# Projections of the first attention at head 11, semaphores cleared during the up projections, eight eviction buffers

## The chip, the cores and the metric

The kernel is one program on all 8 cores of a Trainium2 chip, one launch. Each core produces one batch element of the output. The metric is device time in microseconds of the slowest core. The engines of a core are TensorE (PE), VectorE (DVE), ScalarE (ACT), GpSimd (POOL) and SyncE (SP), which issues every DMA here. They run in parallel and are ordered by semaphores alone.

## The reference, cut to what matters

The input `x` is (8, 256, 128) and the context has the same shape. Four layers follow one another, each a cross-attention and a feed-forward block, with a layer norm ahead of each. The change touches the first layer only:

```python
q = x @ Wq.T; k = context @ Wk.T; v = context @ Wv.T      # 16 heads of 8
att = softmax(einsum('bhqd,bhkd->bhqk', q, k) * scale); o = einsum('bhqk,bhkd->bhqd', att, v)
x = x + o @ Wo.T + bo
# feed-forward 0: 32 experts, 4 per token by a gate, with a capacity, and one shared expert
w, idx = _gate(xf, wg)
h = silu(xe @ w1[e]) * (xe @ w3[e]);  out = (h @ w2[e]) * w
x = x + y + silu(xf @ sw1) * (xf @ sw3) @ sw2
```

The capacity of an expert counts over all batches, so every core has to know the gates of all 2048 tokens.

## The kernel before, in words

Every core runs the first attention for all eight batches (`attention_all`, its own batch first), because the routing needs all tokens. Everything behind it is done for its own 256 tokens alone, as two halves of 128.

**The first attention.** `step(b)` runs over the 16 heads of batch b. At each head TensorE computes transposed scores (L477) for the exponential (ACT L696) and, four heads ahead of them (`LAG`), plain scores (L454) from which DVE takes the row maximum (L760). The operands are stacks: q and k are each split into three bf16 parts which, repeated, lie in 48 rows per head in `c.qs` and `c.ks` (two buffers, u = b % 2). For a batch the way to the stacks is long. `norm.tensor` turns the normalised tokens (L235), ACT copies them (L242), `project_qk` multiplies by Wq and Wk (L422, L423), ACT copies the result (`take_qk`, L657), GpSimd splits it (`split_qk`, five operations of lines L901 and L906), SP writes the parts to DRAM (`write_parts`, L372) and reads them back in stacked order (`load_stacks`, L385 and L388). SP may overwrite a half of the stacks only when the scores of the batch that used that buffer have passed head 8 or head 16. TensorE waits for the stacks of b+1 at heads 4 and 12 of step b. The names that end in `_AT` say at which head an item stands in TensorE's and ACT's lists. GpSimd has a list of its own per step: the row maxima of a half of the heads (`split_max`), the values (`take_v`), `split_qk`, `normalise` of a later batch (L218) and `add_bias` (L948). One PSUM bank (`AUX`) holds in turn the projections, the turned tokens and the turned maxima (`turn_max`, L461), which is why each of them waits for the copy of the one ahead of it. During every step SP also issues a piece of the weights of the feed-forward block.

**The up projections** of feed-forward 0 are 33 units (32 experts and the shared one). TensorE computes two products (L1338), ACT evicts both (L1369, L1370), and GpSimd multiplies them (`gate`, L1467). DVE meanwhile ranks the gates (`vector_route`) and then makes the masks of the second attention (`vector_masks`, L1151). At its end GpSimd clears the semaphores of the first attention and raises `cleared`, for which TensorE, ACT and DVE wait.

**The down projections** of feed-forward 0 (L1523) are 17 items per half, two experts each, in four PSUM banks. DVE adds the odd items and the last one to `x` (L1566, L1571). ACT evicts the even ones with the gate as scale (`weigh_down`, L1535) into `scaled_out`, which has two buffers, and GpSimd adds them up (`pool_sum`, L1547 and L1549; `pool_total`, L1555). `finish` adds both sums; the second attention begins behind it. The lists of all engines from here on are written out by hand. The table-like lines in `own_stages` are these lists.

## Time and profile before

| | us |
|---|---|
| median of 3 timed executions | 394.19 (393.11 to 395.23) |
| the profiled execution, its own time | 397.84 |
| span of its slowest core (core 6) | 396.1 |
| spans of the eight cores | 388.2 to 396.1 |
| PE, DVE, ACT, POOL busy on core 6 | 354.7, 253.0, 251.2, 155.2 |

Times in rows are microseconds from the start of a core's span; L numbers are lines of the kernel before. A row of the timeline has start, duration, engine, line, operation, output and input with their shapes, the number of merged records, and in brackets the idle time ahead of it with what ended it.

### The profile page before, as it was taken

The numbers are of one execution on the slowest core, as the hardware profiler recorded it, in microseconds if no ns is written. First come the engines' busy times: TensorE is split into PE (matmuls) and PEld (weight loads), VectorE is DVE, ScalarE is ACT, GpSimd is POOL, SyncE is SP. The second block draws the span as 40 slices with busy tenths as digits, with TensorE's granted clock in tenths as the row PEclk, the third lists the DMA queues.
The fourth block names the chain that finished last, engine by engine and source line by source line (L and its number), as shares of the span: only waits on it lengthen the run. The fifth ranks groups of instructions, "written<-read, shape, count | busy, mean of one in ns | idle before, by whom it ended". The sixth has DMA issues, their size and how long they took to land.

```text
span 396.1 us, 9108 instructions; the slowest of 8 cores (388.2 to 396.1 us)
## 1 busy us (share of the span) xinstructions
PE 354.7 (90%) x3235; PEld 264.0 (67%) x3235; DVE 253.0 (64%) x803; ACT 251.2 (63%) x588; POOL 155.2 (39%) x333
## 2 busy tenths in 40 slices
PE   3878999998999799989879999899897799999995
PEld 1655665665665364668668756799654467999995
DVE  6587588876788488457946876467776964331122
ACT  3387687886788487549565456532573387786461
POOL 7658476563552132356998770131112111000000
PEclk9699999999999699999999999999999999999999
DMA  4365635455543956032020296120500000000000
GB/s 130 115 152 134 161 120 163 125 158 133 180 136 97 316 150 258 2 81 52 10 72 2 97 373 237 42 54 2 214 2 2 0 3 2 2 2 0 9 2 8
DMA packets 39941, 37.60 MB, mean 95 GB/s; under 512 B 3749, under 2 KB 36952, under 8 KB 38872
## 3 DMA queue, kind: packets, MB, share of 16 engines
q1 hardware_dynamic: 39896, 37.01, 31.7%
q8 instruction: 26, 0.43, 0.5%
q14 instruction: 19, 0.16, 0.1%
HBM read 29.78 MB, written 7.21 MB: 93 GB/s over the span
## 4 chain that ended last, share of the span: by engine, by line
PE 48%; POOL 15%; DVE 14%; issue 6%; ACT 6%; DMA 6%; SPq 3%; POOLq 0%; DVEq 0%; ACTq 0%
PE bank L2279 11%; PE bank L2332 9%; DVE a_nmax L760 5%; PE bank L491 4%; DMA ks<-a_k_dram 4%; DVE h_nmax L1873 3%; PE bank L477 3%; POOL f_pooled L1549 2%; POOL a_rest L906 2%; PE bank L1970 2%; PE bank L454 2%; PE bank L1338 2%; PE bank L1942 2%; SPq L372 2%; POOL a_parts L901 2%
## 5 line engine op out<-in xcount | busy, mean ns | idle before, releaser
L760 DVE TENSOR_REDUCE a_nmax<-bank 128x2 f32<-128x512 f32 x128 | 82.5, 687 | 32.4 <-PE bank L454 31.9
L696 ACT ACTIVATE a_probs<-bank 128x512 f32<-128x512 f32 x128 | 71.0, 605 | 21.1 <-PE bank L477 20.2
L454 PE MATMUL bank<-ks,qs 96*128 96x256 bf16 x256 | 50.1, 278 | 5.6 <-DMA ks<-a_k_dram 5.0
L477 PE MATMUL bank<-qs,ks 128*128 128x256 bf16 x256 | 49.9, 277 | 2.2 <-ACT qs L664 1.5
L2279 PE MATMUL bank<-xnT,expert_weights 128*128 128x128 f32 x384 | 47.6, 277 | 1.6 <-issue 1.6
L2279 PEld LDWEIGHTS bank<-xnT,expert_weights 128*128 128x128 f32 x384 | 44.9, 192 | 2.4 <-issue 2.0
L491 PE MATMUL bank<-a_probs,vaug 128*32 128x256 f32 x512 | 35.1, 393 | 1.8 <-ACT a_probs L696 1.7
L1873 DVE TENSOR_REDUCE h_nmax<-bank 128x2 f32<-128x512 f32 (+1 forms) x48 | 29.6, 641 | 9.0 <-PE bank L1859 6.2
L477 PEld LDWEIGHTS bank<-qs,ks 128*128 128x128 bf16 x256 | 21.2, 98 | 19.8 <-issue 8.6
L454 PEld LDWEIGHTS bank<-ks,qs 96*128 96x128 bf16 x256 | 22.7, 99 | 14.4 <-DMA ks<-a_k_dram 5.8
L1338 PE MATMUL bank<-xnT,expert_weights 128*128 128x256 f32 x132 | 31.5, 386 | 0.8 <-ACT ctxT L1370 0.8
L1953 ACT ACTIVATE own_probs<-bank 128x512 f32<-128x512 f32 (+1 forms) x48 | 25.3, 560 | 7.7 <-PE bank L1942 6.8
L1467 POOL TENSOR_TENSOR expert_weights<-ctxT 128x256 f32<-128x256 f32 x33 | 24.1, 753 | 13.4 <-ACT ctxT L1370 13.1
L1338 PEld LDWEIGHTS bank<-xnT,expert_weights 128*128 128x128 f32 x132 | 23.9, 190 | 6.6 <-ACT ctxT L1370 2.8
L901 POOL TENSOR_SCALAR a_nparts<-a_nmax 128x16 bf16<-128x16 f32 x16 | 3.4, 214 | 52.2 <-DVE a_nmax L760 52.1
L491 PEld LDWEIGHTS bank<-a_probs,vaug 128*32 128x32 f32 x512 | 13.6, 110 | 15.0 <-issue 5.9
L1716 POOL TENSOR_SCALAR h_wide<-h_st 128x1 f32<-128x1 f32 x14 | 2.7, 190 | 52.0 <-DVE h_st L1710 51.8
L664 ACT ACTIVATE qs<-bank 32x512 bf16<-32x512 bf16 x32 | 18.6, 584 | 6.0 <-PE bank L461 5.5
L2297 ACT ACTIVATE ctxT<-bank,f_b 128x128 f32<-128x128 f32 x68 | 18.7, 398 | 5.8 <-PE bank L2332 4.4
L2297 ACT ACTIVATE xnT<-bank,f_b 128x128 f32<-128x128 f32 x60 | 16.3, 394 | 9.3 <-PE bank L2332 4.8
L1369 ACT ACTIVATE ctxT<-bank 128x256 f32<-128x256 f32 x33 | 12.9, 392 | 12.8 <-PE bank L1338 6.8
L2332 PE MATMUL bank<-expert_weights,ctxT 128*128 128x128 f32 x164 | 20.9, 276 | 0.0
(346 smaller groups left out, 745.2 us busy)
## 6 DMA issues: line engine op xcount, KB each, us to landing
expert_weights<-in_f_weights SPq DMA_DIRECT2D x8, 1024.0 KB, 10.5
expert_weights<-in_f_weights SPq DMA_DIRECT2D x8, 792.0 KB, 6.8
ks<-a_k_dram SPq DMA_DIRECT2D x32, 96.0 KB, 4.2
expert_weights<-in_f_weights SPq DMA_DIRECT2D x4, 768.0 KB, 11.6
qs<-a_q_dram SPq DMA_DIRECT2D x14, 192.0 KB, 3.6
a_k_dram<-a_parts SPq DMA_DIRECT2D x8, 192.0 KB, 2.2
a_q_dram<-a_parts SPq DMA_DIRECT2D x7, 192.0 KB, 2.2
ks<-a_k_dram SPq DMA_DIRECT2D x6, 192.0 KB, 3.1
```

Source lines behind the costliest of these rows:

```text
L454: i = pe.matmul(bank[:, t * S:(t + 1) * S], q[:, t * P:(t + 1) * P], k, start=True, stop=True)
L477: i = pe.matmul(bank[:, t * S:(t + 1) * S], k[:, t * P:(t + 1) * P], q, start=True, stop=True)
L491: i = pe.matmul(c.psum[PVB][32 * j:32 * j + 32, columns], c.vaug[:, u, t, h, :], probs[:, h % (2 * QUARTER), t * S:(t + 1) * S], start=(t ...
L696: act.activation(probs[:, h % (2 * QUARTER), :], c.psum[SCB[(H * b + h) % len(SCB)]][:, :], ACT.Exp, scale=SCALE).then_inc(exp_done, 1)
L760: dve.tensor_reduce(nmax[:, h // 8, :, h % 8], c.psum[MAXB[h % 2]][:, :].rearrange("p (t k) -> p t k", t=2), AXX, ALU.max, negate=True).th ...
L1338: i = pe.matmul(self.bank(n)[:, k * self.COLUMNS:(k + 1) * self.COLUMNS], self.w[:, n, k * P:(k + 1) * P], self.c.xnT[:, 0:self.COLUMNS], ...
L1467: pool.tensor_tensor(self.hidden[:, n, :], self.act_out[:, n % self.SLOTS, :], self.linear[:, n % self.SLOTS, :], ALU.mult).then_inc(self. ...
L1873: dve.tensor_reduce(h.nmax[:, g // 4, g % 4 * 2:g % 4 * 2 + 2], bank[:, 0:2 * width].rearrange("p (h k) -> p h k", h=2), AXX, ALU.max, neg ...
L1953: act.activation(own.probs[:, nth % 4, 0:width], own.score_turns.bank(self.turn_of(t, g))[:, 0:width], ACT.Exp, scale=self.SCALE).then_inc ...
L2279: i = pe.matmul(bank[:, b * P:(b + 1) * P], self.w[:, e, b, :], h.xnT, start=True, stop=True)
L2297: i = act.activation(self.hidden[nth % self.RING][:, k * P:(k + 1) * P], bank[:, k * P:(k + 1) * P], ACT.Gelu, bias=self.b1[:, e, k:k + 1])
L2332: ins = pe.matmul(bank[:, 0:D], self.hidden[nth % self.RING][:, i * P:(i + 1) * P], self.w[:, e, self.UP + i, :], start=(i == 0), stop=(i ...
```

## The change

It has three parts.

1. In the first attention the projections move from head 3 to head 11 and belong to the batch three ahead (`AHEAD`) instead of two; the turning of normalised tokens and its copy move from head 11 to head 3. In step 0 the projections of batch 2 stay at head 3 and those of batch 3 are added at head 11. In GpSimd's list `normalise` and `add_bias` now stand ahead of `split_max(b + 1, 0)` and `split_qk` behind it.
2. GpSimd clears the first attention's semaphores behind gate 18 of the up projections instead of behind the last gate and the finished routing.
3. In the down phase `scaled_out` becomes eight buffers, six of them in an area of `ctxT` that the up projections used, so the third eviction waits for the last gate. `nparts` of the two halves is cleared behind the first `add_bias`, and the masks of the third attention behind the second one, instead of ahead of the first sum. ACT's small Exp, which pulls in that function's table, moves from ahead of the first eviction to behind the first two stack copies of the second attention.

```diff
@@ -308,14 +308,14 @@
-        WEIGH_AT, QK_AT, LAST_HEADS_AT, TURN_O_AT, LAST_MAX_AT, OUT_AT, NORM_AT, HEADS_AT, MAX_AT = 1, 3, 3, 7, 6, 11, 11, 15, 13
-
-        TAKE_QK_AT, LAST_PV_AT, TAKE_LAST_MAX_AT, TAKE_O_AT, PV_AT, COPY_NORM_AT, TAKE_MAX_AT = 3, 0, 6, 9, 9, 13, 13
+        WEIGH_AT, NORM_AT, LAST_HEADS_AT, TURN_O_AT, LAST_MAX_AT, OUT_AT, QK_AT, HEADS_AT, MAX_AT = 1, 3, 3, 7, 6, 11, 11, 15, 13
+
+        COPY_NORM_AT, LAST_PV_AT, TAKE_LAST_MAX_AT, TAKE_O_AT, PV_AT, TAKE_QK_AT, TAKE_MAX_AT = 3, 0, 6, 9, 9, 13, 13
...
         FIRST_WARM, SPLIT_WARM = 4, 2
-        PREPARED = 4
+        PREPARED, AHEAD = 4, 3
         FIRST_TURN_AT, FIRST_SCORE_AT = 7, 10
@@ -522,7 +522,7 @@
             def step(b):
-                u, first, last, ends = b % 2, b == 0, b + 2 >= B, b + 1 == B
+                u, first, ends = b % 2, b == 0, b + 1 == B
                 if b == 1:
@@ -542,27 +542,32 @@
                         project_v(len(V_AFTER) + LATE_V_AT.index(h))
-                    if h == QK_AT and not last:
+                    if h == NORM_AT and b + AHEAD < B:
                         pe.wait_ge(mT_read, 4 * b + 2)
-                        project_qk(b + 2)
+                        if first:
+                            project_qk(AHEAD - 1)
+                        else:
+                            norm.tensor(pe, c.xn, b + AHEAD, AUX, norm.normed, 1)
                     if h == LAST_HEADS_AT and not first:
...
-                        if last:
+                        if first:
+                            pe.wait_ge(qk_read, AHEAD - 1)
+                        elif b + AHEAD < B:
+                            pe.wait_ge(norm.copied, b + AHEAD + 1)
+                        else:
                             pe.wait_ge(mT_read, 4 * b + 2)
-                        else:
-                            pe.wait_ge(qk_read, b + 2)
                         turn_max(b, 1)
...
                         project_out(b - 1)
-                    if h == NORM_AT and b + PREPARED < B:
+                    if h == QK_AT and b + AHEAD < B:
                         pe.wait_ge(mT_read, 4 * b + 4)
-                        norm.tensor(pe, c.xn, b + PREPARED, AUX, norm.normed, 1)
+                        project_qk(b + AHEAD)
                     if h == HEADS_AT:
@@ -587,8 +592,8 @@
                         pe.wait_ge(mT_read, 4 * b + 4)
-                        if b + PREPARED < B:
-                            pe.wait_ge(norm.copied, b + PREPARED + 1)
+                        if b + AHEAD < B:
+                            pe.wait_ge(qk_read, b + AHEAD)
                         turn_max(b + 1, 0)
@@ -687,7 +692,7 @@
             def step(b):
-                u, first, last, ends = b % 2, b == 0, b + 2 >= B, b + 1 == B
+                u, first, ends = b % 2, b == 0, b + 1 == B
                 for h in range(H):
@@ -699,14 +704,17 @@
                         take_o(b - 1)
-                    if h == TAKE_QK_AT and not last:
-                        take_qk(b + 2)
+                    if h == COPY_NORM_AT and b + AHEAD < B:
+                        if first:
+                            take_qk(AHEAD - 1)
+                        else:
+                            norm.scalar(act, b + AHEAD, AUX, 1)
                     if 0 <= h - TAKE_LAST_MAX_AT < 2:
...
                         take_pv(b, 0)
-                    if h == COPY_NORM_AT and b + PREPARED < B:
-                        norm.scalar(act, b + PREPARED, AUX, 1)
+                    if h == TAKE_QK_AT and b + AHEAD < B:
+                        take_qk(b + AHEAD)
                     if 0 <= h - TAKE_MAX_AT < 2 and not ends:
@@ -967,15 +975,15 @@
                     take_v(b + 1, 1 - b % 2)
-                if b + 2 < B:
-                    split_qk(b + 2)
                 if b == 0:
-                    normalise(PREPARED)
+                    split_qk(AHEAD - 1)
+                if b + PREPARED < B:
+                    normalise(b + PREPARED)
+                add_bias(b)
                 if b + 1 < B:
                     split_max(b + 1, 0)
-                add_bias(b)
-                if b + PREPARED + 1 < B:
-                    normalise(b + PREPARED + 1)
+                if b + AHEAD < B:
+                    split_qk(b + AHEAD)
                 if b == 0:
@@ -1213,7 +1221,7 @@
-    E, GROUPS, SLOTS, SCALED = 32, 8, 3, 2
+    E, GROUPS, SLOTS, OWN_SCALED, SCALED = 32, 8, 3, 2, 8
     EXPERTS = E + 1
@@ -1227,6 +1235,7 @@
     KEYS_AT, PARTS_AT, VALUES_AT = 12, (16, 20, 24), 28
+    CLEAR_AT = 18
     ITEMS = E // 2 + 1
@@ -1249,7 +1258,9 @@
         self.warm, self.spare, self.flag = sb("warm", [P, 1]), sb("spare", [P, 4]), sb("flag", [P, TILES])
-        self.scaled_out = sb("scaled_out", [P, self.SCALED, 2, D])
+        self.scaled_out = sb("scaled_out", [P, self.OWN_SCALED, 2, D])
+        self.more_scaled = (c.ctxT[:, self.COLUMNS:self.COLUMNS + 2 * width]
+                            .rearrange("p (s j d) -> p s j d", j=2, d=D))
         self.pooled, self.pooled_sum, self.sums = sb("pooled", [P, 2, D]), sb("pooled_sum", [P, OWN, D]), sb("sums", [P, OWN, D])
@@ -1467,11 +1478,16 @@
-    def gpsimd_ups(self, chain, pool):
+    def gpsimd_ups(self, chain, pool, first_sem):
...
             self.gate(pool, n)
+            if n == self.CLEAR_AT:
+
+                pool.wait_ge(self.shifted, 1)
+                pool.wait_ge(self.host.weights_in, 16 * self.host.n_weights)
+                first_sem.clear_numbers(pool).then_inc(self.cleared, 1)
             if n in self.PARTS_AT:
@@ -1524,6 +1540,11 @@
+    def scaled(self, n):
+
+        slot = n % self.SCALED
+        return self.scaled_out[:, slot, :, :] if slot < self.OWN_SCALED else self.more_scaled[:, slot - self.OWN_SCALED, :, :]
+
     def weigh_down(self, act, t, k):
@@ -1531,8 +1552,10 @@
         at_least(act, self.summed, n - self.SCALED + 1)
+        if n == self.OWN_SCALED:
+            act.wait_ge(self.hidden_done, self.EXPERTS)
         for j, e in enumerate(self.members(k)):
-            i = act.activation(self.scaled_out[:, n % self.SCALED, j, :], self.down_bank(t, k)[:, j * D:(j + 1) * D], ACT.Copy,
+            i = act.activation(self.scaled(n)[:, j, :], self.down_bank(t, k)[:, j * D:(j + 1) * D], ACT.Copy,
                                scale=self.W[:, t, e:e + 1])
@@ -1541,7 +1564,7 @@
         at_least(pool, self.summed, n)
-        new = self.scaled_out[:, n % self.SCALED, :, :]
+        new = self.scaled(n)
         if k == 0:
@@ -2875,7 +2898,6 @@
         act.wait_ge(f0.cleared, 1)
-        act.activation(own.warm[:, 0:1], c.ones[:, 0:1], ACT.Exp)
         f0.weigh_down(act, 0, 0)
@@ -2896,6 +2918,7 @@
         a1.stack(act, 0, 1)
+        act.activation(own.warm[:, 0:1], c.ones[:, 0:1], ACT.Exp)
         keys2.scalar_keys(act)
@@ -3282,15 +3305,9 @@
         first[4](chain, pool)
-        f0.gpsimd_ups(chain, pool)
-        pool.wait_ge(f0.gates_ready, 1)
-        a0_sem.clear_numbers(pool).then_inc(f0.cleared, 1)
+        f0.gpsimd_ups(chain, pool, a0_sem)
+        f0.pool_sum(pool, 0, 0)
         chain(pool.memset(own.minus_half[:, :], -0.5))
-        for h in own.halves:
-            chain(pool.memset(h.nparts[:, :, :], 0.0))
-            pool.memset(h.nparts[:, :, 0:1], 1.0).then_inc(own.parts_cleared, 1)
-        keys2.gpsimd_masks(chain, pool)
-        f0.pool_sum(pool, 0, 0)
         f0.pool_sum(pool, 0, 2)
@@ -3305,6 +3322,9 @@
         a1.add_bias(pool, 0)
+        for h in own.halves:
+            chain(pool.memset(h.nparts[:, :, :], 0.0))
+            pool.memset(h.nparts[:, :, 0:1], 1.0).then_inc(own.parts_cleared, 1)
         f0.pool_sum(pool, 1, 6)
@@ -3316,6 +3336,7 @@
         a1.add_bias(pool, 1)
+        keys2.gpsimd_masks(chain, pool)
         keys2.gpsimd_values(pool)
```

## Rows read from the trace of the kernel before

**Rows 1.** Spans and granted clock of three of the eight cores.

```profile
core 0: 394.3 us, clock 0.994
core 6: 396.1 us, clock 0.983
core 7: 388.2 us, clock 0.994
```

**Rows 2.** TensorE's waits, cores 6, 0 and 7 in turn: us, times, longest.

```profile
PE bank L454 <- DMA ks<-a_k_dram: 5.0, 3, 3.0
PE bank L454 <- DMA ks<-a_k_dram: 4.5, 2, 2.4
PE bank L454 <- DMA ks<-a_k_dram: 0.2, 1, 0.2
```

**Rows 3.** Chain that ended last, core 6, step 5: start us, us, what.

```profile
115.11 0.60 POOL a_parts L901
...
118.97 0.63 POOL a_parts L901
...
122.80 2.20 DMA a_q_dram<-a_parts
...
125.90 5.68 DMA ks<-a_k_dram
```

**Rows 4.** Core 6 by stretches of 4 us: busy (records), clock, DMA share, GB/s.

```profile
132.00:136.00 4.00, 4.00 (x28) 1.61 (x25) 1.43 (x3) 1.06 (x2) 0.00 (x0) 0.50 0.99 351
```

**Rows 5.** Timeline, core 6, step 0: start us, us, record [idle before <-releaser].

```profile
38.14 1.58 POOL L218 TENSOR_SCALAR xn<-x,a0n_st,a0n_rstd 128x128 f32<-128x128 f32 x2
...
39.87 0.41 PE L235 MATMUL bank<-ident,xn 128*128 128x128 f32 x2 [1.65 <-POOL xn L218]
...
41.18 0.72 POOL L948 TENSOR_TENSOR x<-x,a_bo 128x256 f32<-128x256 f32 x1
...
42.86 0.28 PE L461 MATMUL bank<-identb,a_nparts 128*32 128x128 bf16 x2
```

**Rows 6.** Timeline, core 6, end of step 1 and head 3 of step 2.

```profile
58.07 0.39 ACT L242 ACTIVATE xnT<-bank 128x256 f32<-128x256 f32 x1
...
64.57 0.21 POOL L901 TENSOR_SCALAR a_nparts<-a_nmax 128x16 bf16<-128x16 f32 x1 [2.55 <-DVE a_nmax L760]
...
64.66 0.63 ACT L657 ACTIVATE a_qk<-bank 128x512 f32<-128x512 f32 x1
```

**Rows 7.** Timeline, core 6, last up projections and first down projections.

```profile
200.37 2.77 POOL L1467 TENSOR_TENSOR expert_weights<-ctxT 128x256 f32<-128x256 f32 x4
...
201.85 1.28 ACT L2878 ACT_TABLE_LOAD   x1
...
202.41 1.04 DVE L1151 TENSOR_SCALAR a_maskq<-a_rawq 128x512 bf16<-128x512 int32 x1 [3.29 <-POOLq L90]
...
202.42 3.81 PE L1523 MATMUL bank<-expert_weights 128*128 128x128 f32 x32 [1.49 <-issue]
...
203.38 0.45 DVE L1151 TENSOR_SCALAR a_maskk<-a_rawk 128x512 bf16<-128x512 int32 x1
...
204.17 1.08 POOL L1140 TENSOR_SCALAR a_kmb<-a_km 1x256 bf16<-1x256 int32 x1
...
206.52 0.40 POOL L1547 TENSOR_SCALAR f_pooled<-f_scaled_out 128x256 f32<-128x256 f32 x1
...
207.01 0.63 ACT L1535 ACTIVATE f_scaled_out<-bank,f_W 128x128 f32<-128x128 f32 x2 [2.35 <-POOL f_pooled L1547]
...
208.23 2.46 POOL L1549 TENSOR_TENSOR f_pooled<-f_pooled,f_scaled_out 128x256 f32<-128x256 f32 x3 [0.43 <-POOL f_pooled L1549]
```

**Rows 8.** Timeline of GpSimd, core 6, gates beside VectorE's routing.

```profile
188.45 2.19 POOL L1467 TENSOR_TENSOR expert_weights<-ctxT 128x256 f32<-128x256 f32 x2
```

**Rows 9.** Timeline of GpSimd, core 6, its last sum of the downs.

```profile
223.55 0.45 POOL L1555 TENSOR_TENSOR f_pooled_sum<-f_pooled 128x128 f32<-128x128 f32 x1
```

**Rows 10.** Timeline of ScalarE, core 6, after the first stacks.

```profile
225.13 0.38 ACT L1125 ACTIVATE a_k<-bank 128x256 f32<-128x256 f32 x1 [1.14 <-PE bank L1104]
```

## The prediction

> **What bounds the kernel now.** I read the spans of the cores first, since the time is that of the slowest. Core 7 needs 388.2 us and core 6 396.1, at almost the same clock [rows 1]. TensorE is the busiest engine, so I looked next at its waits core by core. The one row that differs is the wait for the stacks of the first attention: 5.0 us on core 6, 4.5 on core 0, 0.2 on core 7 [rows 2]. Subtracted, core 0 comes to 389.8 and core 7 to 388.0. On core 6 a second loss follows from the first. Behind the longest wait (3.0 us) the granted clock of TensorE is 0.50, its 1.2 GHz level, for a whole stretch of 4 us [rows 4], which costs some 2 us, so core 6 without its waits comes to about 389.
>
> The chain says why the stacks are late. In step 5 the split of the projections starts at 115.1 and ends at 119.6, the last write lands at 125.0, and the load lands at 131.6 [rows 3]. That is 16.5 us from the split to TensorE. A step takes some 16 us. And the split of batch b+2 cannot begin before head 3 of step b, while its stacks are due at head 4 of step b+1, 17 heads on. There is no slack, and what the DMAs take on a given core decides.
>
> In the down phase I read the timeline. GpSimd finishes its last gate at 203.14 and starts its first sum at 206.52, clearing and making masks between the two [rows 7]. ACT's third eviction waits 2.35 us for that sum, because there are two buffers [rows 7]. GpSimd's list then runs nearly without a gap to 224.0 [rows 9], where `finish` waits for it. GpSimd bounds this phase.
>
> **Part 1, the stacks.** The projections of a batch now run eight heads earlier, about 8 us. The first half of the stacks can be loaded from head 8 of the step before its use, 12 heads ahead of the need, instead of about 5. Write and read back take 12.0 us (119.6 to 131.6 [rows 3]). A split that starts at head 13 ends at about head 2 of the next step, and the writes end near head 8, where the loads become legal anyway. A load as slow as 5.68 us [rows 3] then lands around head 14, some 6 us early. The largest wait was 3.0, so I take all of them as gone. That brings the slowest core to the 389.8 of core 0, and with it the clock's loss on core 6 goes too. The number of projections, turnings and copies is the same. SP issues the same DMAs; the last half of a stack is still bound to head 16 of the step, and the feed-forward's weights are queued behind it as before.
>
> In step 0 TensorE waits 1.65 us at head 11 for normalised tokens, and resumes behind the turned maxima at 42.86 [rows 5]. The tokens are no longer turned there. But the maxima are now split behind `add_bias`, another 0.72 us [rows 5]: normalising ends at 39.72, the bias at 40.5, the split (1.4 us, about 39.80 to 41.2 before) at about 41.95. The turned maxima come at about 42.1 instead of 42.86: 0.75 us gained. Bounds are 0 (another releaser at 42.8) and 1.65.
>
> At head 13 the turned maxima now wait for a copy of 0.63 us in place of one of 0.39, which began at 58.07 [rows 6]. It would end at 58.70 instead of 58.46, at most 0.24 us later in each of four steps: 0 to 1.0, and I take 0.3, because GpSimd's split of the maxima ended at about that time itself.
>
> GpSimd's split of the projections, 4.5 us [rows 3], now starts at about 58.7 and ends at about 63.2, ahead of the maxima of the second half, which it took up at 64.57 after 2.55 us of idling [rows 6]. It has 1.3 us to spare, so this costs nothing. Without that cover every step would be late by what is over.
>
> **Part 2, the clearing.** Behind gate 18 it stands in a list that runs gate on gate, at 0.69 us each (2.77 for four [rows 7]). A range clear is an instruction of the sequencer, which in this trace falls inside the execution of a gate. I cost it at 0.1 and bound it by 0 and half a gate, 0.35. Its wait for `shifted` and for weights is met long before. What it frees: TensorE idled 1.49 us and DVE 3.29 us for `cleared` [rows 7]. TensorE starts the downs at about 201.0 instead of 202.4. DVE makes its two masks beside the last gates instead of beside GpSimd's memsets. The pair took 1.04 and 0.45 us [rows 7], the same work each time. Gates can suffer from DVE: two of them took 2.19 us [rows 8] while DVE combined two SBUF tensors, against 1.4 for two otherwise. I bound the delay of the last gate by 0 and twice 0.45 and take 0.45.
>
> The Trainium skill, page "SBUF — State Buffer", section "Who interferes with whom", says that VectorE and GpSimd share one port pair, held for a whole instruction, which VectorE takes when both its inputs lie in SBUF or in its two-port mode. The stretched gates [rows 8] agree with it. By that rule the masks would hold the gates only if they run in the two-port mode; then the sum has 0.9 in place of 0.45, otherwise 0.
>
> **Part 3, the downs.** Before: 3.38 us from the last gate (203.14) to the first sum (206.52) [rows 7]. After: about 0.08, for GpSimd's first sum needs only the first eviction. ACT is free at 201.84, no longer loads a table (1.28 us [rows 7]), and has the first item by 202.6, before the last gate. So 3.3 us less. The memsets of `nparts`, which with a small one fill the time to 204.17 [rows 7], some 0.9, now stand between sums of the second half. Eight buffers remove GpSimd's stall of 0.43 us ahead of its third sum [rows 7]. With 0.45 and 0.1 from part 2 the last sum ends 3.3 − 0.9 + 0.4 − 0.45 − 0.1 = 2.25 us earlier; I take 2.3. Its bounds are 3.3 − 0.9 − 0.9 − 0.35 = 1.15 and 3.3 − 0.9 + 0.4 = 2.8. TensorE does not bound it: 8 items in 3.81 us [rows 7] are 0.95 per pair, 17 pairs in 16.2 us from 201.0, against GpSimd until about 221.5. The masks of the third attention (from 204.17 [rows 7], 2.4 us) now stand behind the second `add_bias`. What waits for them is a stack that is loaded for use 30 us later, so they cost nothing.
>
> ACT loads the table behind the second stack copy. It was idle there for 1.14 us before taking a key [rows 10], so 1.28 plus 0.2 makes that key 0.35 late; GpSimd's rotation, which uses it, has more than 1 us of waiting ahead of it. Nothing on the path.
>
> The Trainium skill, page "ScalarE: Activation LUTs", section "What ACT_TABLE_LOAD costs", gives about 1283 ns for the load and about 1380 ns of drain. The load is 1.28 us here too [rows 7], and started 0.01 us behind ACT's last eviction, so this row has no drain ahead of it; with the page's drain the key would be some 1.7 us late.
>
> **The sum**, made against the profiled execution: span 396.1 → 389.8 (waits) − 0.75 + 0.3 − 2.3 = 387.05 us. Around the span lie 1.74 us (397.84 − 396.1), so 388.8. That execution was 3.65 us above the median of 394.19. If the timed ones had shorter waits and the rest is equal, the same floor holds and the median is 388.8. If they were shorter in proportion it is 385.2. The spread of waits between cores speaks for the first, and I take 388.0.
>
> **Rivals.**
>
> *The stacks stay late* (0.13): the parts are now written just behind the issue of a piece of weights, and queue behind it, so TensorE waits as before. For it: 351 GB/s and a DMA share of 0.99 in the stretch of weights [rows 4]. Against it: 6 us of slack. Only 0.45 and 2.3 are gained, 394.19 − 2.75 = 391.4.
>
> *The downs gain nothing* (0.12), because the gates end later or DVE and ACT take turns on four banks more slowly than GpSimd: 388.0 + 2.3 = 390.3.
>
> *A new wait in every step* (0.05), the case on the other side: GpSimd's split of the projections runs ahead of the second half of the maxima. If it ends more than the spare 1.3 us late, `turn_max` at head 6 and with it head 8 are late in five steps. A wait of 1.3 us in each eats the whole gain of 6.2 (five make 6.5); with 1.8 us they make 9, giving 397.0. For it: these five operations are the longest on GpSimd. Against it: they were as long before, beside the same reductions of DVE.
>
> *Neither part does anything* (0.04): 394.2.
>
> **How the numbers follow.** My forecast has 0.66, with a range of its own from 385 (proportional reading) to 390 (bounds of the unknown costs). Taking in the two rivals with one part failing gives 384.9 to 391.4; left out are the slower case, the null case and the edges of the others. A change within 0.5%, 2 us, cannot be told from none. Below 392.2 lie the forecast and nearly all of the first two rivals: faster 0.89, same 0.06, slower 0.05.
>
> **What would show it.** In the new trace no wait of TensorE for `ks` from DRAM on any core; spans of the cores within 3 us of each other; no 0.50 clock between 84 and 137 us; in step 0 no wait for L218; TensorE's first down within 0.3 us of its last up; GpSimd's first sum within 0.2 us of its last gate; about 2.3 us less from the last gate to the second `pool_total`. I am wrong if TensorE waits at the turned maxima of the second half, if the gates end later relative to the end of the attention by over 0.9 us, or if DVE's `finish` waits for something other than GpSimd.

## The result and the profile after

The changed kernel takes 388.24 us (median; 387.74 to 389.88). The kernel before took 394.49 us beside it (393.11 to 395.23). The ratio is 0.985, with a 95% interval of 0.982 to 0.989: faster by 1.5%, which is 6 us. The forecast was 388.0. (Executions in which the cores of a die ran at a lower clock are left out of every range, ratio and median here and below, except for the one in the median of 388.24, which is 388.21 without it.)

The spans of the cores come first again. Columns are as in [rows 1].

```profile
core 0: 384.3 us, clock 0.989
core 1: 382.7 us, clock 1.000
core 2: 386.0 us, clock 1.000
...
core 7: 385.1 us, clock 0.987
```

The slowest core needs 386.0 us where it needed 396.1 [rows 1], and 387.74 − 386.0 = 1.74 us still lie around the span, as the prediction took it. The cores lie 3.3 us apart; the three shown of the kernel before lie 7.9 apart.

A core's span can be cut at four marks that every kernel here has. They say where the 10.1 us between the two slowest cores lie:

| us | core 6 before | core 2 changed |
|---|---|---|
| start to the first transposed score product | 27.4 | 27.9 |
| first to last transposed score product ("the attention" below) | 133.9 | 125.9 |
| last score product to the first gate | 3.6 | 3.6 |
| first gate to the second total | 58.7 | 55.9 |
| second total to the end | 172.5 | 172.7 |

**The attention.** These are two of TensorE's waits between 25 and 156 us on core 2, and below them the one of core 1 that answers to the first (us, times, longest). Core 1 has no wait for the stacks. (Its own wait of 1.1 us for the maxima lies at 23.66, ahead of that stretch.)

```profile
PE bank L461 <- POOL a_nparts L909: 1.7, 4, 1.1
...
PE bank L454 <- DMA ks<-a_k_dram: 0.9, 1, 0.9
```

```profile
PE bank L461 <- POOL a_nparts L909: 0.6, 3, 0.2
```

The longest wait for the maxima on core 2, 1.1 us, lies before 28 us, at the start of step 0. A wait for the stacks is left, but only one, 0.9 us at most: on core 2 and on four other cores (0.7, 0.6, 0.3, 0.2), none on three. The timeline of core 2 shows where:

```profile
44.94 1.05 SPq L388 DMA_DIRECT2D ks<-a_k_dram  x2
...
49.76 0.39 PE L454 MATMUL bank<-ks,qs 96*128 96x256 bf16 x2 [0.92 <-DMA ks<-a_k_dram]
```

This is head 4 of step 1, so the stack of batch 2. The projections of that batch stayed at head 3 of step 0. Only those of batch 3 and later run earlier. From 84 to 136 us the granted clock is 1.00 in every stretch of 4 us of all eight cores; the 0.50 of [rows 4] has no counterpart.

Another low clock is not touched by the change. It lies at the start of the first attention. This is core 0 of the kernel before (columns as in [rows 4]):

```profile
28.00:32.00 4.00, 4.00 (x20) 3.04 (x19) 2.77 (x4) 2.33 (x5) 1.83 (x3) 0.60 0.75 133
```

Five cores of the kernel before (0, 1, 2, 4, 5) have 0.60 to 0.73 in this stretch, and the other three 1.00. Of the changed kernel, core 7 has 0.65 there, core 5 has 0.91 with 0.66 in the stretch ahead of it, and the others 1.00. It costs up to 1.2 us. From the copy of the first turned maxima to that of the second half are 9.09 us on core 0 and 7.88 on core 6, both before.

Head 11 to 13 of step 0 on core 2, against [rows 5]:

```profile
38.59 0.59 PE L422 MATMUL bank<-xnT,a_wq 128*128 128x256 f32 x2
...
38.67 1.59 POOL L218 TENSOR_SCALAR xn<-x,a0n_st,a0n_rstd 128x128 f32<-128x128 f32 x2
...
40.23 0.72 POOL L956 TENSOR_TENSOR x<-x,a_bo 128x256 f32<-128x256 f32 x1
...
41.04 0.21 POOL L909 TENSOR_SCALAR a_nparts<-a_nmax 128x16 bf16<-128x16 f32 x1
...
42.61 0.27 PE L461 MATMUL bank<-identb,a_nparts 128*32 128x128 bf16 x2 [0.23 <-POOL a_nparts L909]
```

TensorE projects batch 3 here instead of waiting 1.65 us for tokens, and GpSimd does bias, then maxima. From the step's first score product to the turned maxima are 14.71 us (27.90 to 42.61); on core 6 before it was 15.46 (27.40 to 42.86). "Score product" means the transposed one (L477) here.

**The downs**, core 2, against [rows 7]:

```profile
191.65 0.85 DVE L1159 TENSOR_SCALAR a_maskq<-a_rawq 128x512 bf16<-128x512 int32 x1
...
192.19 0.91 POOL L1190 TENSOR_TENSOR vaug<-a_values,a_bv 128x256 f32<-128x256 f32 x1
192.43 0.95 DVE L1159 TENSOR_SCALAR a_maskk<-a_rawk 128x512 bf16<-128x512 int32 x1
...
193.06 2.96 POOL L1478 TENSOR_TENSOR expert_weights<-ctxT 128x256 f32<-128x256 f32 x4
...
193.28 4.95 PE L1539 MATMUL bank<-expert_weights 128*128 128x128 f32 x40
...
194.60 1.15 ACT L1558 ACTIVATE f_scaled_out<-bank,f_W 128x128 f32<-128x128 f32 x4
...
195.99 0.41 POOL L1570 TENSOR_SCALAR f_pooled<-f_scaled_out 128x256 f32<-128x256 f32 x1
196.12 0.63 ACT L1558 ACTIVATE ctxT<-bank,f_W 128x128 f32<-128x128 f32 x2 [0.37 <-POOL expert_weights L1478]
```

TensorE begins its downs while GpSimd still makes four gates, and ACT has two items evicted before they end. GpSimd's first sum starts at once behind the last gate, at 195.99 against 196.02 (merged rows overlap by some hundredths). The third eviction, the first that goes into the area of `ctxT`, waits 0.37 us for the last gate, and nobody waits for it. GpSimd still bounds the phase at its end: `finish` waits 1.22 us for the second total.

```profile
213.17 1.28 ACT L2921 ACT_TABLE_LOAD   x1
213.31 0.46 POOL L1578 TENSOR_TENSOR f_pooled_sum<-f_pooled 128x128 f32<-128x128 f32 x1
...
213.87 0.52 DVE L1603 TENSOR_TENSOR x<-x,f_pooled_sum 128x128 f32<-128x128 f32 x1 [1.22 <-POOL f_pooled_sum L1578]
214.42 1.29 DVE L1896 TENSOR_REDUCE h_nmax<-bank 128x2 f32<-128x512 f32 x2
...
214.57 0.37 ACT L1133 ACTIVATE a_k<-bank 128x256 f32<-128x256 f32 x1
```

The table now loads beside that wait, and nothing waits for the key behind it. From the second total to the end seven cores of the kernel before took 172.5 to 172.6 us (core 7 took 173.5), the changed ones 172.7 to 172.8. These 0.1 to 0.2 us are lost again. part3_only has them too and part1_only does not; no run says which move of part 3 costs them.

The whole phase by its four marks, as starts of instructions on core 2, in us (with the runs of the next section; the other cores agree within 0.2 but for masks_back):

| kernel | gates, first to last | last gate to first sum | first sum to second total | first gate to second total |
|---|---|---|---|---|
| before | 37.5 | 4.1 | 17.1 | 58.7 |
| changed | 37.9 | 0.7 | 17.3 | 55.9 |
| part1_only | 37.5 | 4.1 | 17.1 | 58.7 |
| part2_only | 37.9 | 3.8 | 16.8 | 58.5 |
| part3_only | 37.5 | 1.6 | 17.8 | 56.9 |
| parts_2_and_3 | 37.9 | 0.7 | 17.3 | 55.9 |
| masks_back | 37.9 | 3.8 | 17.3 | 59.0 |
| table_back | 37.9 | 1.5 | 17.5 | 56.9 |
| two_buffers | 38.0 | 0.7 | 17.4 | 56.1 |
| dve_masks_late | 37.5 | 0.7 | 17.4 | 55.6 |
| masks_late_router_early | 37.5 | 0.7 | 16.5 | 54.7 |

### The profile page after: what moved, and what is told of

It is laid out like the page before. It is cut to its first block, busy times and chain, and to the rows that moved or that the text cites. A ratio compares the mean times of both kernels' runs of the same rounds, so it can differ in the third digit from the quotient of the medians.

```text
span 386.0 us, 9104 instructions; the slowest of 8 cores (382.7 to 386.0 us)
## 1 busy us (share of the span) xinstructions
PE 352.4 (91%) x3235; PEld 263.7 (68%) x3235; DVE 254.7 (66%) x803; ACT 250.6 (65%) x588; POOL 155.8 (40%) x333
## 4 chain that ended last, share of the span: by engine, by line
PE 58%; DVE 16%; ACT 8%; POOL 7%; issue 5%; DMA 3%; SPq 1%; POOLq 0%; DVEq 0%
PE bank L2302 11%; PE bank L2355 9%; PE bank L491 7%; PE bank L477 5%; PE bank L454 4%; DVE h_nmax L1896 3%; PE bank L1349 3%; ACT a_probs L701 3%; ACT qs L669 3%; POOL f_pooled L1572 3%; DVE a_nmax L768 2%; PE bank L1993 2%; PE bank L1965 2%; PE bank L1882 1%; DVE qs L1216 1%
## 5 line engine op out<-in xcount | busy, mean ns | idle before, releaser
L477 PE MATMUL bank<-qs,ks 128*128 128x256 bf16 x256 | 49.3, 274 | 2.4 <-ACT qs L669 1.7
L454 PE MATMUL bank<-ks,qs 96*128 96x256 bf16 x256 | 49.3, 274 | 1.6 <-DMA ks<-a_k_dram 0.9
L491 PE MATMUL bank<-a_probs,vaug 128*32 128x256 f32 x512 | 34.3, 385 | 1.8 <-ACT a_probs L701 1.7
L477 PEld LDWEIGHTS bank<-qs,ks 128*128 128x128 bf16 x256 | 21.0, 97 | 20.3 <-ACT a_probs L701 8.3
L2374 DVE SCALAR_TENSOR_TENSOR x<-bank,f_W,x 128x128 f32<-128x128 f32 x24 | 8.4, 349 | 19.2 <-PE bank L2355 19.2
```

The costliest lines, as they stand in the source:

```text
L454: i = pe.matmul(bank[:, t * S:(t + 1) * S], q[:, t * P:(t + 1) * P], k, start=True, stop=True)
L477: i = pe.matmul(bank[:, t * S:(t + 1) * S], k[:, t * P:(t + 1) * P], q, start=True, stop=True)
L491: i = pe.matmul(c.psum[PVB][32 * j:32 * j + 32, columns], c.vaug[:, u, t, h, :], probs[:, h % (2 * QUARTER), t * S:(t + 1) * S], start=(t ...
```

## The experiments

Each run stands beside its own executions of the kernel before, and the ratios are to those: 395.05 us (median) for the first four runs, 395.44 for masks_back to pool_plus4, 395.33 for pool_plus2 to masks_late_router_early.

**part1_only: the kernel before with the schedule of the projections alone.**

```
-  QK_AT ... NORM_AT ... TAKE_QK_AT ... COPY_NORM_AT = 3 ... 11 ... 3 ... 13
+  NORM_AT ... QK_AT ... COPY_NORM_AT ... TAKE_QK_AT = 3 ... 11 ... 3 ... 13
+  PREPARED, AHEAD = 4, 3
-  if h == QK_AT and not last: ... project_qk(b + 2)
+  if h == QK_AT and b + AHEAD < B: ... project_qk(b + AHEAD)
```

> The kernel before with part 1 alone: projections at head 11, turned tokens at head 3, GpSimd's list in the new order. Theory: the waits for the stacks are most of the loss of the slow cores, so part 1 alone takes what is left when the 2.8 us that the downs gained in the traces are taken off the whole 6.2: 394.4 - 3.4 = 391.0 us, spans of the cores within 4 us of each other, waits of TensorE for the stacks under 1.3 us on every core. Rival: the downs gave nearly all of the gain, and part 1 leaves 393.5 or more.

Measured 390.87 us (390.67 to 391.71), ratio 0.989 (0.985 to 0.993), with an attention of 124.7 to 126.5 us from first to last score product where the kernel before needs 126.9 to 133.9. The wait for the stacks is 1.3 us on core 0, at the bound that was expected, and less on the others; the downs are unchanged. The mechanism holds.

**part2_only: the clearing alone.** The wait for the finished routing and the clear stand behind gate 18.

```
+  if n == 18: wait shifted; clear the first attention's semaphores; inc cleared
   ...
-  (the same, behind the last gate)
```

> The kernel before with part 2 alone: first semaphores cleared behind gate 18. Theory: GpSimd bounds the downs, so TensorE's 1.5 us and VectorE's 3.3 us of waiting for the clearing are worth nothing by themselves; the masks of VectorE now run beside the last gates, which end 0.2 to 0.4 us later, and the first sum with them: 394.4 to 394.8 us. Rival: TensorE's idle 1.5 us were on the path, 392.9 us.

Measured 395.96 us, ratio 1.001 (0.998 to 1.004). First gate to second total: 58.5 in place of 58.7. On core 2 TensorE no longer waits 1.5 us for the clearing, and waits for ACT instead, 3.5 us over three waits in place of 2.0 over two. Nothing, as expected.

**part3_only: the downs alone.**

```
-  SCALED = 2
+  OWN_SCALED, SCALED = 2, 8      # six in ctxT; the third eviction waits for the last gate
-  memset nparts; keys2.gpsimd_masks      (ahead of the first sum)
+  memset nparts behind add_bias(0); keys2.gpsimd_masks behind add_bias(1)
-  act.activation(own.warm, ones, Exp)    (ahead of the first eviction)
+  the same behind the first two stack copies
```

> The kernel before with part 3 alone: eight buffers, GpSimd's clearings and masks and ScalarE's table behind, the semaphores cleared at the end of the ups as before. Theory: the first sum then waits only for the first eviction, which ends about 0.5 us behind the last gate instead of 3.4, and VectorE's masks stay away from the gates: first sum 2.8 us earlier, 394.4 - 2.5 = 391.9 us, about as good as parts 2 and 3 together. Rival: the parts need each other, since TensorE, ScalarE and VectorE wait for the clearing: no more than 1 us gained, 393.4 or more.

Measured 393.77 us, ratio 0.996 (0.993 to 0.999). First gate to second total: 56.9, so 1.8 us less and not 2.5. The missing part is in two rows of core 2:

```profile
198.75 10.29 PE L1526 MATMUL bank<-expert_weights 128*128 128x128 f32 x90 [1.49 <-issue]
...
200.26 0.40 POOL L1557 TENSOR_SCALAR f_pooled<-f_scaled_out 128x256 f32<-128x256 f32 x1 [0.81 <-ACT f_scaled_out L1545]
```

TensorE waits 1.49 us for the clearing, so the first eviction is late and GpSimd now waits for it. Part 2, which is worth nothing alone, is worth about 1.0 us behind part 3.

**parts_2_and_3: all but the projections' schedule.**

> The kernel before with parts 2 and 3. Theory: 2.8 us less, as the traces have it from the first gate to the first row maximum of the second attention, 391.6 us, and the spans of the cores as far apart as before (8 us) with waits for the stacks of up to 5 us. Rival: the slowest core's waits shift so that less than 1.5 us is left, 393 us.

Measured 392.19 us, ratio 0.993 (0.988 to 0.997); first gate to second total 55.9, all of the changed kernel's. The attention stays at 126.4 to 131.3 us. So 2.8 us come from parts 2 and 3, the rest from part 1. By the ratios, part 1 gives 4.5 us, parts 2 and 3 2.9, and all three 5.9; the intervals are wide enough for that gap.

**masks_back: the changed kernel, with GpSimd's clearing and masks ahead of the first sum again.**

```
+  memset nparts; keys2.gpsimd_masks(chain, pool)
   f0.pool_sum(pool, 0, 0)
```

> The changed kernel with one thing undone: GpSimd clears nparts and makes the masks of the third attention between its last gate and its first sum again. If the gain of the downs lies in that place, the first sum starts about 3.3 to 3.4 us behind the last gate (0.7 in the changed kernel), the memsets of 0.55 us leave the second half, and from the first gate to the second pool_total 55.9 us become 55.9 + 2.7 - 0.5 = 58.1; the time is some 2 us longer than the changed kernel's. If the gain lies in the eight buffers and the table (rival), both stay within 0.5 us of 55.9.

Measured 391.01 us, ratio 0.988 (0.984 to 0.993). That is more than the expected 2 us over the changed kernel, and in the phase 59.0 instead of 58.1: all of the gain of 2.8 is gone, and 0.3 more. two_buffers, measured beside it, took 388.67. Of the extra 0.9 us, 0.4 lie ahead of the first sum. It starts 3.8 us behind the start of the last gate, which is 3.1 us behind its end; the expected 3.3 to 3.4 counted from the end, the 0.7 beside it from the start. The other 0.5 lie behind the first sum. Where they come from shows in TensorE's waits on core 2, and in its stretches (columns as in [rows 4]):

```profile
PE bank L1539 <- DVE f_sums L1594: 3.5, 1, 3.5
```

```profile
206.00:208.00 2.00, 2.00 (x12) 2.00 (x13) 1.61 (x5) 0.51 (x2) 1.60 (x5) 0.68 0.00 0
208.00:210.00 2.00, 2.00 (x11) 1.93 (x10) 0.87 (x4) 0.98 (x4) 1.76 (x3) 0.50 0.00 0
210.00:212.00 2.00, 2.00 (x16) 1.73 (x15) 1.45 (x6) 0.49 (x3) 1.36 (x4) 0.97 0.00 0
```

GpSimd's first total is late, DVE waits in `finish` for it (3.81 us), its items of the second half stand behind that in its list, the banks stay full, and TensorE stops for 3.5 us (0.8 in the changed kernel). Behind the stop its granted clock is 0.50, the 1.2 GHz level. On core 0 the longest matmul of the downs takes 581 ns; 275 is the median. Now ACT waits for TensorE, and GpSimd has two gaps ahead of its last sums, 0.20 us behind ACT and 0.57, where the changed kernel has none. On cores 0 and 5 the low clock lasts about 3 us longer and the phase takes 60.0 and 60.5.

**two_buffers: the changed kernel with `SCALED = 2` and no wait for the last gate.**

```
-  OWN_SCALED, SCALED = 2, 8
+  OWN_SCALED, SCALED = 2, 2
...
-  if n == self.OWN_SCALED:
-      act.wait_ge(self.hidden_done, self.EXPERTS)
```

> The changed kernel with two eviction buffers in place of eight, and without the wait for the last gate that the third buffer needed. If buffers matter only as the prediction has it, GpSimd stalls again ahead of an early sum for about 0.4 us and the way from the first gate to the second pool_total is 56.2 to 56.4 us in place of 55.9. If the eight buffers carry more (DVE, ACT and GpSimd then wait for each other at every pair), it is 57 us or more. If they carry nothing, 55.9.

Measured 388.67 us (388.14 to 388.93), ratio 0.982 (0.978 to 0.986). Phase 56.1 against 55.9 on core 2, 55.9 to 56.1 on all. GpSimd's timeline:

```profile
196.35 0.41 POOL L1568 TENSOR_SCALAR f_pooled<-f_scaled_out 128x256 f32<-128x256 f32 x1
...
196.94 2.47 POOL L1570 TENSOR_TENSOR f_pooled<-f_pooled,f_scaled_out 128x256 f32<-128x256 f32 x3
```

The stall of 0.43 us [rows 7] isn't back. The eight buffers are worth 0.1 to 0.2 us at most. What took the stall away is then the earlier start of the evictions; that is argued, not tested.

**table_back: the changed kernel with the small Exp ahead of the first eviction.**

> The changed kernel with the load of the table for Exp and the small activation behind it (1.48 us together) ahead of ACT's first eviction again. The first eviction then starts at about 203.3 in the scale of the changed kernel's trace less what it waited for clearing: ACT is free at 201.85 and TensorE has the first item by about 194 + ... of the same stretch, so the first sum starts up to 1.5 us later. Theory: the first sum waits for ACT, so the last gate to the first sum goes from 0.7 us to between 0.9 and 2.2, and the sums end later by as much. Rival: ACT had time for the table before its first item came, and nothing moves (0.7 and 55.9 us).

(The sum in that text is left unfinished; its bounds are 0.9 to 2.2 us against 0.7.)

```
+  act.activation(own.warm, ones, Exp)
   f0.weigh_down(act, 0, 0)
   ...
-  act.activation(own.warm, ones, Exp)    (behind the first two stack copies)
```

Measured 389.38 us (388.66 to 389.55), ratio 0.984 (0.980 to 0.988). The last gate to the first sum takes 1.5 us, the phase 56.9: 1.0 us.

```profile
193.56 0.38 ACT L1381 ACTIVATE ctxT<-bank 128x256 f32<-128x256 f32 x1
...
193.95 1.28 ACT L2901 ACT_TABLE_LOAD   x1
...
195.25 0.20 ACT L2901 ACTIVATE own_warm<-ones 128x1 f32<-128x1 f32 x1
195.35 1.12 ACT L1558 ACTIVATE f_scaled_out<-bank,f_W 128x128 f32<-128x128 f32 x4
...
196.05 0.40 POOL L1570 TENSOR_SCALAR f_pooled<-f_scaled_out 128x256 f32<-128x256 f32 x1 [0.81 <-ACT f_scaled_out L1558]
```

The load starts 0.01 us behind the last copy and the next activation 0.02 us behind the load. By the Trainium skill, page "ScalarE: Activation LUTs", section "What ACT_TABLE_LOAD costs", a drain of about 1380 ns comes with it; this row has none.

**pool_plus4 and pool_plus2: the changed kernel with more work on GpSimd in every step.**

```
   split_qk(b + AHEAD)
+  for _ in range(4):          # 2 in pool_plus2
+      tensor_scalar(rest, rest, 1.0, 1.0, mult, mult)      # 128x512 f32
```

> The changed kernel with four more tensor_scalar on GpSimd behind its split of the projections in steps 0 to 4, on the residual part of 128x512 (a product with 1 and 1, which leaves the values as they are). By GpSimd's rows for such sizes they take 2.5 to 4 us in each step. By the rival of a new wait the maxima of the second half have 1.3 us to spare (part 1 left them that), so each of these steps is 1 to 3 us longer, 5 to 14 us in all, and TensorE's wait for the turned maxima of the second half shows. If the slack is larger than the prediction worked out, the attention stays at 125.5 us and the time at 388.2.

> The second dose of the run pool_plus4: two more tensor_scalar of 128x512 on GpSimd behind its split of the projections, in steps 0 to 4, in place of four. Four took 2.72 us in each step (four starts over 97.53 to 100.33, less a gap) and the attention became 7.3 us longer, 1.46 for each of five steps, so 1.26 us were spare. By that slack two, 1.36 us, cost 0.1 in each step: the attention is 126.0 to 126.6 us and the time within 1 us of the changed kernel's. If the cost is in proportion to the work instead (no slack, GpSimd is the bound of each step), the attention is 129.2 us and the time 391.9.

Four operations are 2.72 us a step. pool_plus4 took 394.97 us, ratio 1.000 (0.997 to 1.003): the whole gain is gone. Its attention takes 132.9 us (median of the cores), 7.3 more. TensorE waits for the turned maxima (core 2):

```profile
PE bank L461 <- POOL a_nparts L909: 7.8, 9, 2.4
```

With two operations, 1.36 us, the attention takes 126.4 us (median of the cores), 0.8 more, and the profiled execution 388.02. This is the only execution of it that counts, and the same median lies between 125.1 and 125.9 us in the other runs built on the changed kernel whose attention is untouched. Twice the work costs nine times as much, so there is a threshold and no proportional cost.

Averaged over five steps the slack would be 2.72 − 1.46 = 1.26 us by one dose and 1.36 − 0.16 = 1.20 by the other. But the steps are not alike. In pool_plus2 the waits at head 6 are two, in steps 1 and 5 (core 2):

```profile
51.52 0.27 PE L461 MATMUL bank<-identb,a_nparts 128*32 128x128 bf16 x2 [1.01 <-POOL a_nparts L909]
...
114.23 0.27 PE L461 MATMUL bank<-identb,a_nparts 128*32 128x128 bf16 x2 [0.95 <-POOL a_nparts L909]
```

Measured from the turned maxima of the first half (head 13) to those of the second half (head 6), steps 2 to 4 take 8.23 us in the changed kernel, 8.23 with two operations and 8.82 with four. So their slack is 2.72 − 0.59 = 2.1 us. Step 5 takes 8.01, 8.83 and 10.23 us, so its slack is 1.36 − 0.82 = 0.5 us, and again 2.72 − 2.22 = 0.5. Step 1 has less than 1.36 as well. The prediction's 1.3 us is how long GpSimd idles ahead of these maxima. In steps 2 to 4 of the changed kernel it does (core 2, step 2):

```profile
65.42 0.21 POOL L909 TENSOR_SCALAR a_nparts<-a_nmax 128x16 bf16<-128x16 f32 x1 [1.34 <-DVE a_nmax L768]
```

TensorE comes to the turned maxima there another 0.8 us later. Ahead of step 5 there is less to spare, and the average of the five comes near 1.3 by chance.

**dve_masks_late: the changed kernel with DVE's two masks behind item 3 of the downs.**

```
-  keys1.vector_masks(dve)
   ...
   f0.add(dve, 0, 3)
+  keys1.vector_masks(dve)
```

> The changed kernel with DVE's two masks made behind its combination of item 3 of the downs, no longer beside the last gates. Theory: the masks hold GpSimd up (its addition of the values and four gates took 3.87 us with them and 3.49 without), so the gates take 37.5 us again in place of 37.9, and the way from the first gate to the second pool_total is 55.5 in place of 55.9. DVE is behind by some 1.5 us at that place and catches up while it waits for GpSimd's first total. Rival: the masks were not what stretched the gates (TensorE's downs and ACT's evictions run beside them as well), and nothing moves, or DVE's lateness holds TensorE at the banks and it is longer.

Profiled execution 387.60 us, ratio 0.980 (0.977 to 0.984), from two executions. The gates take 37.5 us again and the phase 55.6:

```profile
190.45 0.73 POOL L1190 TENSOR_TENSOR vaug<-a_values,a_bv 128x256 f32<-128x256 f32 x1
191.13 2.79 POOL L1478 TENSOR_TENSOR expert_weights<-ctxT 128x256 f32<-128x256 f32 x4
```

0.73 and 2.79 us in place of 0.91 and 2.96. The masks did hold GpSimd up, by 0.35 us. The phase is 0.3 shorter.

**masks_late_router_early: a version to beat both.** Beside the masks, GpSimd's three operations for the last feed-forward's router move ahead of the gates, where it waits for the attention's tail.

```
+  f3.make_router(pool)
   f1.root(chain, pool, 0)
   ...
-  f3.make_router(pool)     (between two sums of the second half)
```

> A version to beat the changed kernel: DVE's masks late as in the run dve_masks_late, and GpSimd's three operations for the router of the fourth feed-forward (about 0.8 us between two sums) moved ahead of the gates' chain, where it waits for the attention's tail. Theory: 0.4 us from the masks and 0.8 from the router, so first gate to second pool_total 54.7 us in place of 55.9 and a time of about 387.0. Rival: behind GpSimd's sums another engine is now next (TensorE's and ACT's items of the second half), and less than half of the 0.8 shows.

> The kernel of the run masks_late_router_early once more, in more rounds, because that call left only three undisturbed executions of it. Theory: 1.2 us less than the changed kernel, whose ratio to the kernel before is 0.985, gives 0.982 (0.979 to 0.985) and a time of 386.5 to 387.5; rival: the 1.2 us are taken back before the end on the slowest core, and the ratio is 0.985 or more.

Profiled execution 386.50 us, ratio 0.980 (0.975 to 0.985). Run again as both_again it took 385.95 to 387.27 us, ratio 0.975 (0.970 to 0.981), more than the 0.982 that was expected; the kernel before beside it took 394.81 to 398.55 (median 395.46). The phase takes 54.6 to 54.9 us on all cores in both, 1.2 less than the changed kernel in the middle. The time agrees with that: of its seven executions only one (388.05) is above the changed kernel's fastest, 387.74. The changed kernel was not run beside it, so the size of the difference rests on the phase.

## Why the prediction was right, and where it was not

**The waits for the stacks: right, but for the first.** The prediction said no wait on any core. Five cores show one of 0.2 to 0.9 us, for the one batch whose projections were not moved. The prediction argued for "the projections of a batch" in general and did not ask which batch keeps its old place. No other wait is left; whether the others have the 6 us of slack that were worked out, no run tests. The clock's loss behind the waits went with them, as predicted.

**The floor: 0.7 us too high.** The prediction worked out about 389 for core 6 without its waits and their clock loss, and then took the 389.8 of core 0 as what is left. But core 0 lost 1.2 us to the low clock at the start of the attention (0.60 from 28 to 32 us), which core 6 didn't have. Core 0's 389.8 is no floor; it holds a loss of another kind, and one that falls on other cores in other executions.

**Step 0: the local term right, its sum wrong.** −0.75 was forecast and 0.75 measured. But the attention of a core without waits fell by more. Before, core 7 had 0.2 us of waits for stacks and took 126.9 us; changed, cores 0 and 1 take 124.7. These are the stretches from one copy of turned maxima to the same copy a step later, of core 7 before and core 1 changed (columns as in [rows 4]), first in step 0, then between steps 4 and 5:

```profile
23.56:41.20 17.64, 14.72 (x140) 10.06 (x141) 12.28 (x26) 12.51 (x24) 14.66 (x26) 1.00 0.62 144
103.64:119.12 15.48, 14.88 (x151) 9.62 (x151) 12.17 (x29) 12.69 (x25) 8.56 (x20) 1.00 0.53 149
```

```profile
23.97:40.74 16.77, 15.30 (x141) 10.49 (x142) 12.27 (x26) 12.70 (x24) 13.61 (x23) 1.00 0.69 145
103.18:117.80 14.62, 14.02 (x147) 8.92 (x147) 12.07 (x29) 12.08 (x24) 8.29 (x19) 1.00 0.56 166
```

Step 0 is 0.87 us shorter although TensorE is 0.58 us busier: the groups of that stretch say why (before, then changed).

```profile
L235 PE MATMUL bank<-ident,xn 128*128 128x128 f32 x6 | 1.0, 276 | 1.6 <-POOL xn L218 1.6
L422 PE MATMUL bank<-xnT,a_wq 128*128 128x256 f32 x2 | 0.6, 380 | 0.0
```

```profile
L422 PE MATMUL bank<-xnT,a_wq 128*128 128x256 f32 x4 | 1.2, 380 | 0.0
...
L235 PE MATMUL bank<-ident,xn 128*128 128x128 f32 x4 | 0.6, 272 | 0.0
```

Step 0 has two projections now, one of them in the hole where TensorE waited for tokens. The stretch into step 5 has none (x147 in place of x151) and is 0.86 us shorter, 14.62 for 15.48. "The number of projections is the same" was true, and the wrong inference was that their cost is the same: one of six moved into idle time. The prediction counted the hole once, as 0.75, when the two stretches together gave 0.87 + 0.86. This is read from the traces of the two kernels; no run separates it further.

**The copy at head 13: smaller.** 0 to 1.0 was allowed and 0.3 taken. The stretches of steps 1 to 4 compare as 15.81, 15.47, 15.69, 15.47 us before and 15.86, 15.52, 15.54, 15.52 after. Three are 0.05 longer and one 0.15 shorter: nothing. (The stretch into step 6, 15.02 us before and 14.60 after, holds core 7's wait for the stacks.)

**The downs: 2.3 forecast, 2.8 measured**, which is its upper bound. Term by term:

- First sum behind the last gate: 3.3 forecast, 3.4 measured (4.1 to 0.7). table_back puts 0.8 to 1.0 of it on the table, masks_back 3.1 on GpSimd's masks and memsets; they overlap, as they ran side by side.
- The memsets behind `add_bias` stand from 207.54 to 208.11, 0.55 us where 0.9 was taken. The 0.9 was read from a gap [rows 7] in which they ran beside VectorE's masks, and there the same memset took twice as long (core 6 before, then core 2 changed):

```profile
203.23 0.31 POOL L3290 MEMSET h_nparts<- 128x64 bf16 x1
```

```profile
207.54 0.15 POOL L3326 MEMSET h_nparts<- 128x64 bf16 x1
```

- The stall of 0.43 is gone, but not by the eight buffers, to which the prediction gave it. two_buffers lacks it too.
- DVE's masks beside the gates: 0.45 taken, 0.4 measured, 0.35 returned by dve_masks_late.
- The clear behind gate 18: 0.1 taken. Gates and masks together lost 0.4, of which the masks are 0.35, so 0.05 at most.

So 3.4 − 0.55 + 0.4 − 0.4 = 2.85. The mark that the prediction named for its 2.3 was the wrong one: the delay of the gates is in the 2.3, so it holds from the first gate (2.8 measured). From the last gate to the second total it is 21.2 us before and 18.0 after, 3.2 less.

The Trainium skill, page "SBUF — State Buffer", section "Who interferes with whom", lets VectorE hold the shared port with two SBUF inputs or in its two-port mode. The mask has one SBUF input. It was 0.45 us in [rows 7] and is 0.95 beside the gates, where GpSimd's rows are longer too: 0.2 us for each mask, neither the 0 nor the 0.9 that the prediction read out of that rule. The ends of the rows say more. With no GpSimd operation beside it a mask takes 0.41 us (part3_only, core 2):

```profile
199.66 0.41 DVE L1151 TENSOR_SCALAR a_maskk<-a_rawk 128x512 bf16<-128x512 int32 x1
```

In the kernel before, the changed one, part2_only, masks_back, two_buffers and dve_masks_late every mask that ran beside GpSimd ended 0.27 to 0.33 us behind the end of a GpSimd operation, on all eight cores, and took 0.41 to 1.05 us according to when that end came. So the mask waited for GpSimd's operation to be over, which agrees with a hold for a whole instruction; by the rule above it then ran in the two-port mode. The price to GpSimd is smaller than a mask's length because the mask's start is hidden behind the operation that it waits for; that last step is argued from the rows.

**The rivals.** Stacks that stay late: no. Downs that gain nothing: no. The new wait in every step was the rival on the other side, and its place was right. Its threshold was right only on the average: 2.1 us in three of the five steps, 0.5 in the last one. The change doesn't reach it, since the split itself is no longer than before (TensorE waits 0.6 us for the maxima on core 1, as on core 7 before).

**The total.** Made for the profiled execution, the sum was 388.8 us and the measurement is 387.74, 1.05 less. By the table of the spans the attention gave 1.25 more than the 6.75 of the forecast (6.3 + 0.75 − 0.3), and the downs 0.5 more; the start took 0.5 and the tail 0.2, which the forecast didn't have. The 1.25 of the attention are 0.7 for the floor, 0.86 for the projection that left step 5, 0.12 for step 0 and 0.3 for the copy, less 0.9 for the wait that stayed on core 2; 0.2 are left open. The forecast of 388.0 lay 0.8 below its own sum, by the choice between two readings of the median. That choice was argued from the spread of waits between cores, and no run tests it. So the agreement of 0.24 us with the median is in part luck: misses of up to 0.9 us, of both signs, that cancel. Step 0, the clock, the first down and the first sum came as they were to show; the 3 us between cores were missed by 0.3.

## What to carry to other kernels

Ask of a rescheduled loop which iteration keeps its old place (here batch 2, the only wait left), and into which hole the extra copy in the first iteration goes: work that moves from a full step into a wait is a gain of its own. Ask of an engine that waits for two things what each is worth alone and behind the other: the clearing was worth nothing alone and 1.0 us once part 3 was in. A slack that is read from the trace can be tested with doses of dead work, and two doses are enough to tell a threshold from a proportional cost; read the answer step by step, since an average over unlike steps can agree with the forecast by chance. Before one core serves as the floor for another, look at its clock over the same stretch.

## What was not expected of the hardware

- Behind a stop of TensorE of 3.5 us the granted clock fell to 0.50 for about 3 us on six cores and for about 7 on cores 0 and 5 of the same program (masks_back: 59.0 us on core 2, 60.5 on core 5). A stop of 0.8 us at the same place (the changed kernel) brought none.
- At the start of the first attention the clock falls on some cores and not on others, with TensorE as busy ahead of it: 2.14 of 4 us on core 0 of the kernel before (0.60 in the stretch behind it), 2.15 on core 6 (1.00).
- DVE's conversion of 128x512 int32 to bf16 took 0.41 us alone, 1.04 beside GpSimd's last gate and 0.45 beside its memsets [rows 7], 0.55 and 0.94 beside its first sums, and 0.85 and 0.95 beside its gates and its addition of the values. Where it met a GpSimd operation it ended about 0.3 us behind that operation's end, and a memset of 0.15 us beside it took 0.31.
- The load of a function table took 1.28 us, with no gap of more than 0.02 us ahead of it or behind it. Moving it behind other work shortened the phase by 1.0 us (56.9 to 55.9).
